# In four gather passes, one tile of 64 rows of indices is fetched row by row by SyncE and ScalarE instead of GpSimd

### Which function is being tuned?

```python
# layers 1 (two inner layers) and 3: attention
logit = leaky_relu(a_src[src] + a_dst[dst], 0.2)
e = exp(logit - m[dst])
msg = h[src] * (e / segment_sum(e, dst))[:, None]
out = segment_sum(msg, dst)
# layer 2: an MLP on each edge
messages = linear(relu(linear([h[src], edge_attr, glob], Wm1, bm1)), Wm2, bm2)
out = segment_sum(messages, dst)
```

### What does the change do?

A span is now eight halves, 64 tiles; there are 13 of them. In each span after the first, GpSimd gathers 63 tiles. The rows of the last tile are copied from the node table to a buffer in DRAM by 128 DMAs of one row each, 64 issued by SyncE and 64 by ScalarE, eight after each half of the span before. Their addresses come from registers, loaded from an SBUF row of indices. SyncE then moves the staged tile into the ring with one DMA. A list of these indices is written to DRAM once, at the start of the second pass of layer 0. The MLP pass is changed as the attention pass is, with its own width and semaphores; its hunks are left out, and so are new names of semaphores.

```diff
@@ -47,6 +47,9 @@
 NTP = NT + G
 DEEP = 4
 ROUNDS = ITERS * 2 // DEEP
+SPANS = ROUNDS // 2
+SPAN = 2 * DEEP
+HALF_TILE = P // 2
@@ -116,6 +119,8 @@
     msg_d = dram("layer0_messages", [SLOTS, MW])
     oh_d = dram("onehots", [NT // G, P, G * P])
     turned_d = dram("onehots_turned", [NT // G, P, G * P], BF16)
+    named_d = dram("rows_named", [SPANS, P], I32)
+    staged_d = dram("rows_staged", [SPANS, P, D + 8])
@@ -1078,6 +1083,7 @@
         oh = [Yflat[:, q * G * P:(q + 1) * G * P] for q in range(DEEP)]
         ohT = [oh[2 + h] for h in range(2)]
         ixr = [sb(f"ixr{q}", [P, G], I32) for q in range(DEEP)]
+        named = sb("named", [1, P], I32)
@@ -1351,7 +1357,10 @@
                                 sp.sem_inc(spt, 1)
                             sp.dma_start(sent_msgs[q], msg_v[bass.ds(n, 1)].rearrange("k p w -> (k p) w")) \
                                 .then_inc(msg_in[q], 16)
+                    last_tiles = src_ix[:, 0:NT].rearrange("p (s t) -> p s t", s=SPANS)[:, :, SPAN * G - 1]
+                    sp.dma_start(named_d.rearrange("s p -> p s"), last_tiles, allow_slow_non_contiguous=True).then_inc(named_out, 16)
                     looped(sp, rounds, body)
+                    sp.wait_ge(named_out, 16)
@@ -1423,7 +1432,78 @@
 
             nc.scalar.copy(ixr[q][:, :], src_ix[:, bass.ds((r * DEEP + q) * G, G)]).then_inc(ix_ready[q], 1)
 
-        def gather_rows(pool, r, q, first, table, w, summed, signals, ix_ready, rows_in):
+        def gather_spans(pool, *args):
+
+            def two_rounds(i, first):
+                for k in range(2):
+                    for q in range(DEEP):
+                        tiles = G - 1 if k == 1 and q == DEEP - 1 and not first else G
+                        gather_rows(pool, i * 2 + k, q, first and k == 0, tiles, *args)
+            looped(pool, SPANS, two_rounds)
+
+        class StagedRows:
+
+
+            def __init__(self, eng, kind, part, table, w, tick):
+                self.eng, self.kind, self.table, self.w, self.tick = eng, kind, table, w, tick
+                self.first = part * HALF_TILE
+                self.staged, self.named_in = sem("staged"), [sem(f"named_in{h}") for h in range(2)]
+
+            def read_names(self, i, h):
+
+                at = slice(self.first + h * HALF_TILE // 2, self.first + (h + 1) * HALF_TILE // 2)
+                self.eng.dma_start(named[0:1, at], named_d[bass.ds(i, 1), at]).then_inc(self.named_in[h], 16)
+
+            def stage(self, i, m, more):
+
+                h = m * 2 // SPAN
+                if m % (SPAN // 2) == 0:
+                    self.eng.wait_ge(self.named_in[h], i * 16 + 16)
+                    self.eng.sem_inc(self.tick, 1)
+                at = nc.values_load_multi_w_load_instructions(
+                    named[0:1, self.first + m * G:self.first + m * G + G], engines=[self.kind], min_val=0, max_val=N - 1,
+                    skip_runtime_bounds_check_because="they are the edges' sources or a pad's row, both under N")[1]
+                for j in range(G):
+                    self.eng.dma_start(staged_d[bass.ds(i + 1, 1), self.first + m * G + j, 0:self.w],
+                                       self.table[bass.ds(at[j], 1), 0:self.w]).then_inc(self.staged, 16)
+                if more and (m + 1) % (SPAN // 2) == 0:
+                    self.read_names(i + 2, h)
+
+            def wait_staged(self, i):
+
+                self.eng.wait_ge(self.staged, i * (16 * HALF_TILE))
+                self.eng.sem_inc(self.tick, 1)
+
+            def spans(self, half, once_staged, at_end):
+
+                def span(i, stages, more):
+                    for m in range(SPAN):
+                        half(i * 2 + m // DEEP, m % DEEP, i * SPAN + m)
+                        if m == 0 and known(i, 1):
+                            self.wait_staged(i)
+                            once_staged(i)
+                        if stages:
+                            self.stage(i, m, more)
+                    if known(i, 1):
+                        at_end(i)
+                for h in range(2):
+                    self.read_names(1, h)
+                span(0, True, True)
+                with self.eng.Fori(1, SPANS - 2) as i:
+                    span(i, True, True)
+                span(SPANS - 2, True, False)
+                span(SPANS - 1, False, False)
+
+        def hand_over(sp, i, w, acts_staged, ring_free, least, handed):
+
+            sp.wait_ge(acts_staged, i)
+            sp.sem_inc(spt, 1)
+            sp.wait_ge(ring_free, least)
+            sp.sem_inc(spt, 1)
+            sp.dma_start(ring[DEEP - 1][:, G - 1, 0:w], staged_d[bass.ds(i, 1), :, 0:w].rearrange("k p w -> (k p) w")) \
+                .then_inc(handed, 16)
+
+        def gather_rows(pool, r, q, first, tiles, table, w, summed, signals, ix_ready, rows_in):
 
             if not first:
 
@@ -1431,7 +1511,7 @@
                 pool.sem_inc(poolt, 1)
             pool.wait_ge(ix_ready[q], r + 1)
             pool.sem_inc(poolt, 1)
-            for j in range(G):
+            for j in range(tiles):
                 pool.indirect_dma_start(ring[q][:, j, 0:w], None, table,
                                         bass.IndirectOffsetOnAxis(ap=ixr[q][:, j:j + 1], axis=0)).then_inc(rows_in[q], 16)
 
@@ -1449,6 +1529,29 @@
                     body(r, q, r * DEEP + q)
             for q in range(DEEP):
                 body(ROUNDS - 1, q, (ROUNDS - 1) * DEEP + q)
+
+        def each_half_of_spans(eng, body):
+
+            def span(i):
+                for m in range(SPAN):
+                    body(i * 2 + m // DEEP, m % DEEP, i * SPAN + m, i, m)
+            span(0)
+            with eng.Fori(1, SPANS - 1) as i:
+                span(i)
+            span(SPANS - 1)
+
+        def wait_rows(dve, rows_in, handed, r, q, i, m):
+
+            tile = 16
+            if q < DEEP - 1 or not known(i, 1):
+                dve.wait_ge(rows_in[q], r * (tile * G) + tile * G)
+                return
+            dve.sem_inc(dvet, 1)
+            dve.wait_ge(rows_in[q], i * (tile * (2 * G - 1)) + (tile * 2 * G if m == SPAN - 1 else tile * (G + 1)))
+            dve.sem_inc(dvet, 1)
+            if m == SPAN - 1:
+                dve.wait_ge(handed, i * 16)
+                dve.sem_inc(dvet, 1)
 
         def exists(n):
 
@@ -1518,15 +1622,16 @@
                             sp.wait_ge(pe_done, n - DEEP + 2)
                             sp.sem_inc(spt, 1)
                         sp.dma_start(oh[q], oh_d[bass.ds(n, 1)].rearrange("k p w -> (k p) w")).then_inc(oh_in[q], 16)
-                    each_half(sp, load)
+                    StagedRows(sp, mybir.EngineType.SP, 0, table, w, spt).spans(
+                        load, lambda i: None,
+                        lambda i: hand_over(sp, i, w, acts_staged, pe_done, i * SPAN + SPAN - 1 - DEEP + 2, handed))
 
                 @block.gpsimd
                 def _(pool):
                     pool.wait_ge(maxed, 1)
                     pool.partition_all_reduce(gmax_all[:, 0:heads], gmax[:, 0:heads], P, bass.bass_isa.ReduceOp.max) \
                         .then_inc(reduced, 1)
-                    looped(pool, ROUNDS, lambda r, first: [gather_rows(pool, r, q, first, table, w, pe_done, 2, ix_ready, rows_in)
-                                                           for q in range(DEEP)])
+                    gather_spans(pool, table, w, pe_done, 2, ix_ready, rows_in)
 
                 @block.vector
                 def _(dve):
@@ -1536,8 +1641,8 @@
                     dve.wait_ge(exped, 2)
                     meanwhile(nc.vector, then)
 
-                    def half(r, q, n):
-                        dve.wait_ge(rows_in[q], r * (16 * G) + 16 * G)
+                    def half(r, q, n, i, m):
+                        wait_rows(dve, rows_in, handed, r, q, i, m)
                         if not known(n, 1):
                             dve.wait_ge(pe_done, 1)
                         if known(n, 2):
@@ -1589,7 +1694,8 @@
                             ins.then_inc(msg_ready, 1)
 
                         copy_index(r + 1, q, ix_ready)
-                    each_half(act, half)
+                    StagedRows(act, mybir.EngineType.Activation, 1, table, w, actt).spans(
+                        half, lambda i: act.sem_inc(acts_staged, 1), lambda i: None)
 
                 @block.tensor
                 def _(pe):
...
```

More of the change, by code:

```diff
@@ L1090, in gnn @@
         pk = sb("pk", [P, G, 16])
-        poolt, spt = sem("pool_tick"), sem("sync_tick")
+        poolt, spt, dvet, actt = (sem(f"{n}_tick") for n in ("pool", "sync", "vector", "act"))
         Hflat = H[:, :, :].rearrange("p b w -> p (b w)")
@@ L1331, in layer0_src_pass @@
                                                  ("msg_in", "apart", "distance", "oh_ready"))
-            gmax_set = sem("gmax_set")
+            gmax_set, named_out = sem("gmax_set"), sem("named_out")
```

(19 more changed lines are left out.)

### What does the profiler show before the change?

One profiled execution on the slowest core, in us unless ns is written; L12 is line 12 of the kernel. 1 busy time (PEld: TensorE's weight loads), 2 busy tenths in 40 slices (PEclk: granted clock), 3 DMA queues, 4 the chain that ended last, 5 costly groups with the idle time before them and its releaser, 6 DMA issues. The chain is left out here.

```text
span 7299.1 us, 89144 instructions
## 1 busy us (share of the span) xinstructions
PE 3332.8 (46%) x17325; PEld 2967.4 (41%) x17326; DVE 3269.0 (45%) x10164; ACT 1686.0 (23%) x4211; POOL 4958.0 (68%) x5165
## 2 busy tenths in 40 slices
PE   5000001444444754444434444436777775444443
PEld 2000001444444744444434444436677764444443
DVE  8777721232234763333353333344333337444445
ACT  7000001122123842222232222232222224000000
POOL 2677776777777627777747777755777770777775
PEclk9555555666666975555565555656666667666666
DMA  6233332444444624444424444424444431444443
GB/s 231 93 113 113 115 113 88 157 156 152 157 155 150 219 79 131 130 132 133 130 84 137 130 131 134 130 78 130 135 133 135 135 118 44 129 131 130 132 132 106
DMA packets 507456, 942.52 MB, mean 129 GB/s; under 512 B 204299, under 2 KB 240635, under 8 KB 507256
## 3 DMA queue, kind: packets, MB, share of 16 engines
q1 hardware_dynamic: 349240, 637.41, 26.0%
q0 software_dynamic: 158144, 304.31, 14.8%
HBM read 673.90 MB, written 270.84 MB: 129 GB/s over the span
## 5 line engine op out<-in xcount | busy, mean ns | idle before, releaser
L1435 POOL DMA_INDIRECT edge_buf<-node_table,ixr x1664 | 1575.6, 947 | 616.2 <-issue 506.6
L1435 POOL DMA_INDIRECT Y<-node_table,ixr x1664 | 1574.2, 946 | 519.1 <-issue 516.1
L1150 DVE TENSOR_TENSOR ACC<-ACC,bank 128x129 f32 (+2 forms) x3744 | 1092.7, 292 | 1072.1 <-PE bank L1134 499.6
L1601 PE MATMUL bank<-adc,turned_buf 128*128 x2496 | 340.0, 195 | 1474.0 <-issue 510.6
L1318 POOL DMA_INDIRECT layer_messages<-edge_buf,ixr x832 | 811.0, 975 | 292.0 <-issue 263.6
L441 POOL DMA_INDIRECT edge_records<-edge_buf x782 | 765.0, 978 | 255.6 <-issue 244.9
L1601 PEld LDWEIGHTS bank<-adc,turned_buf 128*128 128x128 bf16 x2496 | 256.8, 103 | 1603.5 <-issue 1549.3
L1134 PE MATMUL bank<-edge_buf,Y 128*128 128x129 f32 (+2 forms) x3744 | 819.6, 406 | 146.2 <-ACT edge_buf L1587 96.6
L1134 PE MATMUL bank<-Y 128*128 128x129 f32 (+1 forms) x3328 | 771.7, 423 | 159.5 <-ACT Y L1587 91.7
L1134 PEld LDWEIGHTS bank<-edge_buf,Y 128*128 128x128 f32 x3744 | 765.6, 310 | 174.3 <-DVE ACC L1150 137.1
L1134 PEld LDWEIGHTS bank<-Y 128*128 128x128 f32 x3328 | 721.6, 326 | 182.9 <-issue 88.9
(11 more groups left out here) (296 smaller groups left out, 5250.5 us busy)
## 6 DMA issues: line engine op xcount, KB each, us to landing
Y<-onehots SPq DMA_DIRECT2D x416, 512.0 KB, 3.6
turned_buf<-onehots_turned SPq DMA_DIRECT2D x312, 256.0 KB, 3.8
edge_buf<-edge_records SPq DMA_DIRECT2D x208, 288.0 KB, 2.9
layer_messages<-ACC SPq DMA_DIRECT2D x26, 2112.0 KB
onehots<-Y SPq DMA_DIRECT2D x104, 512.0 KB, 2.7
XI<-layer_messages SPq DMA_DIRECT2D x78, 528.0 KB, 4.4
edge_records<-XI SPq DMA_DIRECT2D x1, 29952.0 KB
onehots_turned<-turned_buf SPq DMA_DIRECT2D x104, 256.0 KB
```

What stands on the lines that cost most here:

```text
L1150: nc.vector.tensor_tensor(acc, acc, places.at(q, j, w), ALU.add).then_inc(added, 1)
L1435: pool.indirect_dma_start(ring[q][:, j, 0:w], None, table, bass.IndirectOffsetOnAxis(ap=ixr[q][:, j:j + 1], axis=0)).then_inc(rows_in[q], 16)
L1601: ins = nc.tensor.matmul(picks(q)[:, j * 6 * heads:(j + 1) * 6 * heads], ohbT[q][:, j * P:j * P + P], adc[:, bass.ds(at[j] * (6 * heads), ...
```

### What were the times without the change?

| | before |
|---|---|
| median of the runs | 7290.65 us |
| the profiled execution, its own time | 7300.91 us |
| its span in the profile | 7299.1 us |
| GpSimd busy | 4958.0 us (68%) |
| TensorE busy | 3332.8 us (46%) |
| VectorE busy | 3269.0 us (45%) |
| ScalarE busy | 1686.0 us (23%) |
| the four passes by destination: indirect gathers | 3328 |
| mean granted TensorE clock | 0.643 of full speed |

### What was predicted before the run?

Pool's gathers were taken to bound all four passes, at 1.254 us a tile. Taking out 48 gathers saves 60 us, the list of indices and pass starts cost about 8: 7290.65 - 60 + 8 = 7239 us, range 7222 to 7310.

### Faster or slower?

Slower: a run takes 1.9% more time than it did.

After the change the kernel takes 7428.39 us (median of 8 runs, 7425.28 to 7432.94), against 7292.53 us before on the same chips (8 runs). The ratio is 1.0187, with a 95% interval of 1.0176 to 1.0198: 136 us slower, where about 52 us faster was forecast. The profiled execution has a span of 7433.1 us, 134.0 us longer than before.

The account below looks back on a forecast made before the run.

Parts of the forecast that it names:

- ScalarE's half: ScalarE in each half: 5.6 us for eight rows, 2.44 scaling, about 0.5 beside it; together 8.5 of 9.9 us, fits.
- The price of a row: Row DMAs on SyncE and ScalarE: 0.33 us of issue, 0.59 us apart; eight rows cost ScalarE an estimated 5.6 us.
- The other side: ScalarE's rows at 1.0 us each make halves outlast Pool's pace: 7478 us, one chance in four.
- the 10.9 of that reckoning: ScalarE's half in the one-head passes, in us, if one row costs it 1.0 us.
- the 8.5 us of the forecast: ScalarE's work in a half: eight rows 5.6 us, scaling 2.44, about 0.5 beside it; a half has 9.9.
- The room in the last pass: Pass of eight heads: Pool bounds it like the others, other engines have room, so it too gains 15 us.
- The starts: List of indices ahead of layer 0's second pass's first messages, and starts of the passes: about 8 us lost together.
- the forecast 15 us less: Each of four passes: 12 gathers of 832 removed at 1.254 us each; 48 make 60 us, all on the path.

### Why was the prediction wrong?

**The main cause: SyncE's sequencer ran out of time.** The prediction said that SyncE, with two large loads a half, would fit eight one-row DMAs more easily than ScalarE. It worked out ScalarE's half and not SyncE's, and this step failed. In the one-head passes after the change, a row takes SyncE 0.98 us (0.71 in the DMA instruction, the rest address registers and gaps), eight take 7.4 to 8.1 us, the read of eight indices 0.73 and the two loads with their arithmetic 1.2 and more. That alone is about the 9.85 us that a half has when GpSimd (Pool) gathers 63 tiles of 64. Besides, SyncE reads the list of indices twice in a span of 64 tiles, hands the staged tile over once, and ends its loop once, which costs it 2.6 us from the branch to its next instruction:

```profile
L1492 SPq COMPARE_BRANCH  x6: 53/56/58, 3043.1 to 3480.5; - x6
L1492 SPq FUSED_REGOPS  x6: 50/50/50, 3045.7 to 3483.1; - x6
```

From the first of these branches to the last are five spans, 87.5 us each, without a wait of SyncE; Pool's own pace is 78.8 us. So the turned one-hots come late, TensorE waits for them in each half (280.0 us of 500), the buffers of gathered rows aren't freed, and Pool stands still: the two one-head passes took 1094.6 and 1091.9 us after the change and 1039.7 and 1039.5 before, the pass of eight heads 1085.0 and 1055.4. The first three spans of a one-head pass are fast (80.3, 78.8 and 78.8 us), though SyncE has no wait in them either. That they live on the lead of the ring and of the loads fits this, and was not tested.

With SyncE's row DMAs replaced by one plain DMA a span, the kernel took 7258.46 us; with ScalarE's replaced instead, 7396.02 us (measured once); with both replaced, 7255.89 us. So ScalarE's rows alone cost nothing that shows, and beside a late SyncE they cost another 16 to 19 us in a one-head pass.

**The price of a row.** It was put at 0.59 us, from two large loads of SyncE that lie so far apart, with 0.33 us in the DMA instruction. That instruction took 0.71 us for a row of 129 words, 0.68 for 136 words and 0.52 for 128 words, and the rows of a one-head pass came 0.98 us apart (1.02 in the mean). This term of the sum is the one that failed, for both engines. At 0.59 us a row SyncE's span would take about 60 us, as an estimate (87.5 less 64 times 0.43), and would fit. It also explains why the MLP pass, with rows of 128 words, was spared (1039.4 to 1024.4 us): with rows cut to 128 words in the attention passes too, the one-head passes took 1024.5 and 1024.3 us and the kernel 7275.07 us. The Trainium skill, page "DMA: Bandwidth & Descriptors", section "Why a DMA increments its semaphore by 16 and not by 1", says that a contiguous row can be split by the largest factor, up to 16, of its number of elements, that a DMA issued by SyncE or ScalarE then runs on so many engines, and that the issuing sequencer itself writes to the semaphore what is missing to 16. For 129, 136 and 128 words that is 3, 8 and 16, and the trace agrees: 3, 8 and 16 data packets a row. Only at 16 is nothing left for the sequencer to write, and only there is the issue short. That the extra write is what costs the 0.15 to 0.19 us fits but was not isolated: width and split changed together.

**The other side was named, with the wrong engine.** The strongest way to a slower kernel was a row of 1.0 us on ScalarE, 7478 us at one chance in four. The measured time lies nearer to it than to the forecast, but by another engine. A row was about that dear on ScalarE, 0.93 us, yet its half came to 9.97 us and not to the 10.9 of that reckoning: its scaling runs while its sequencer reads the indices and issues the first row. Nor did it take the 8.5 us of the forecast. With its rows alone ScalarE needed 79.8 us a span and Pool 78.7, so it did not fit either, but its lag of some 10 us over a pass stayed within the ring's lead, and the one-head passes took 1022.6 and 1022.4 us. Here the outcome was luck: in a longer pass this lag would show. The kind of outcome was more likely than one in four, since the price of a row rested on a DMA of another form.

**The room in the last pass.** The prediction took 15 us from each of the four passes, since Pool waited only 6 us on TensorE. These 6 us say nothing: they are 20 times the gap of 0.3 us that stands before each gather anyway. What counts is that the pass of eight heads, where all 20 lie, already took 1055.4 us and not 1039.5, with gaps of up to 1.9 us before a gather that the profile books under issue: there the circle of VectorE and TensorE takes 10.2 us a half, more than Pool's 10.03. With no row DMA at all that pass took 1053.5 us, so it had 2 us to give and not 15. Of its 1085.0 us after the change the other 31 are SyncE's rows: with SyncE's alone it took 1084.8 us, with ScalarE's alone 1053.2. What holds it at 1067.1 us when rows have 128 words, 14 us above the run without rows, stays open; SyncE waits there 77.7 us of 500, so it isn't SyncE's time alone.

**The starts.** About 8 us were set for the list of indices and the starts of the passes. The first gather came 7.3 us later and the gaps between and behind the passes grew by about 5 us, 12 us together. The list cost 9.7 us of Pool's waiting ahead of the first messages, and the kernel was 10 us faster with the list behind them, in one run.

**What held.** Pool's gather is 0.947 us as before, and where nothing else is late a pass goes to 1022 to 1024 us, the forecast 15 us less and up to 2 more. Without any row DMA the whole change would have been worth 37 us (7293.01 to 7255.89), where 52 was forecast; the row DMAs cost the other 172.

### What carries over to other kernels?

An engine that only issues DMAs has a budget too: before giving it small DMAs, add up its issues, register work and loop ends for a period, for each engine that gets any, and take the price from a DMA of the same form and width. The Trainium skill, "DMA: Bandwidth & Descriptors", section "Issuing engines are not separate DMA queues", calls the sequencer's time to initiate a DMA "usually small relative to the DMA itself"; here, for rows of half a kilobyte, it bounded the two one-head passes and the pass of eight heads. Whether the bounding engine has company is read from how long each of its passes takes and from its longest gaps, whatever they are booked under: one pass 16 us longer than its equals had a second limit close behind, and a saving there was cut off at it.

### What did the runs show of the hardware?

- The DMA instruction of one row from DRAM to DRAM held SyncE for 0.71 us at 516 bytes (3 data packets), 0.68 us at 544 bytes (8) and 0.52 us at 512 bytes (16); before the change a load of 256 or 512 KB into 128 partitions took 0.33 us.
- The median issue of a row on SyncE took 0.708 us with ScalarE issuing rows at the same time and without, but a span of SyncE took 87.5 us with them and 86.2 us without.
- The end of a loop over a body of 64 row DMAs cost SyncE and ScalarE 2.6 us from the branch to the next instruction.
- A DMA of 1664 single words, issued ahead of a stage's loads, put its first data off by 9.7 us.
